# Early-fusion transformer layer on one core: V of image tokens from staged patches, the position part of V made once, the value bias added by GpSimd, a ring of two token sums

**Profiler page.** The page is one execution under the profiler, slowest core; times in us unless marked ns, Lnnn a source line. Parts: engine busy times, 40 slices in busy tenths (PEclk is TensorE's granted clock), DMA queues, the critical chain, the costliest instruction groups (busy, mean ns, idle before and its releaser), DMA issues.

```text
span 1147.1 us, 21808 instructions
## 1 busy us (share of the span) xinstructions
PE 1109.2 (97%) x8072; PEld 1098.5 (96%) x8072; DVE 890.8 (78%) x2269; ACT 540.2 (47%) x1130; POOL 468.4 (41%) x794
## 2 busy tenths in 40 slices
PE   6789999999999999999999998799999999999998
PEld 6689999999999999999999998799999999999997
DVE  5857777777777877877787654788888888888885
ACT  3233334333343333343333333666766766766752
POOL 4324333334333344433343233554544453454541
PEclk9789999999999999999999997899999999999999
DMA  5000000000000000000000000502030312303000
GB/s 165 1 1 1 1 1 2 1 1 1 1 1 1 1 1 1 1 1 1 1 1 1 1 1 10 166 29 95 29 109 19 105 56 69 109 29 95 29 26 27
DMA packets 39420, 34.29 MB, mean 30 GB/s; under 512 B 12484, under 2 KB 35220, under 8 KB 39316
## 3 DMA queue, kind: packets, MB, share of 16 engines
q1 hardware_dynamic: 39315, 32.91, 9.2%
HBM read 23.88 MB, written 9.02 MB: 29 GB/s over the span
## 4 chain that ended last, share of the span: by engine, by line
PE 91%; DVE 4%; DMA 1%; POOL 1%; SPq 1%; issue 1%; ACT 0%; DVEq 0%; ACTq 0%; POOLq 0%
PE ps L1184 43%; PE ps L1253 20%; PE ps L1417 17%; PE ps L1123 8%; DMA posb<-in_L_tok_pos 1%; PE ps L1190 1%; DVE h_lo L1002 1%; PE ps L1191 1%; DMA w_raw<-in_L_ffn_W 1%; POOL w_hi L551 1%; PE ps L1272 0%; DVE w_lo L979 0%; DVE xn L817 0%; POOL x2s L538 0%; SPq L369 0%
## 5 line engine op out<-in xcount | busy, mean ns | idle before, releaser
L1253 PE MATMUL ps<-V_hi,PT_hi 128*128 128x256 f32 (+3 forms) x648 | 184.1, 284 | 0.0
L1253 PE MATMUL ps<-V_hi,PT_lo 128*128 128x256 f32 (+3 forms) x648 | 183.9, 284 | 0.0
L1253 PE MATMUL ps<-V_lo,PT_hi 128*128 128x256 f32 (+3 forms) x648 | 183.8, 284 | 0.0
L604 ACT ACTIVATE probs<-ps,smax 128x1101 f32<-128x1101 f32 (+1 forms) x72 | 84.9, 1180 | 191.2 <-DVE smax L869 191.2
L1417 PE MATMUL ps<-w_hi,h_hi 128*128 128x256 f32 (+1 forms) x576 | 166.2, 289 | 1.5 <-DVE h_lo L1002 1.2
L1417 PE MATMUL ps<-w_hi,h_lo 128*128 128x256 f32 (+1 forms) x576 | 161.6, 281 | 0.0
L1417 PE MATMUL ps<-w_lo,h_hi 128*128 128x256 f32 (+1 forms) x576 | 161.2, 280 | 0.0
L706 ACT ACTIVATE gel<-ps,b_sb 128x384 f32<-128x384 f32 (+1 forms) x192 | 106.4, 554 | 101.9 <-PE ps L1184 83.4
L1184 PE MATMUL ps<-xT_hi,G_hi 128*128 128x368 f32 (+1 forms) x432 | 149.9, 347 | 1.3 <-DVE G_lo L854 1.3
L1002 DVE TENSOR_TENSOR h_lo<-gel,h_hi 128x384 fp32r<-128x384 f32 (+1 forms) x192 | 123.2, 685 | 27.3 <-ACT h_hi L709 27.3
L1184 PE MATMUL ps<-xT_lo,G_hi 128*128 128x368 f32 (+1 forms) x432 | 143.6, 332 | 0.0
(11 more groups left out here) (189 smaller groups left out, 2880.6 us busy)
## 6 DMA issues: line engine op xcount, KB each, us to landing
w_raw<-in_L_ffn_W SPq DMA_DIRECT2D x31, 512.0 KB, 5.5
out<-yb SPq DMA_DIRECT2D x64, 128.0 KB, 1.7
b_raw<-in_L_ffn_b SPq DMA_DIRECT2D x16, 128.0 KB, 5.9
img<-in_x SPq DMA_DIRECT2D x2, 784.0 KB, 5.3
posb<-in_L_tok_pos SPq DMA_DIRECT2D x1, 1024.0 KB, 9.0
Z<-in_txt SPq DMA_DIRECT2D x1, 616.0 KB
out<-yb SPq DMA_DIRECT2D x8, 77.0 KB
w_raw<-in_L_ffn_W SPq DMA_DIRECT2D x2, 256.0 KB, 2.9
```

Source lines behind the costliest of these rows:

```text
L604: act.activation(probs[0:r, 0:S].rearrange("p (a b) -> p a b", b=SW), scores[0:r], ACT.Exp, bias=smax[0:r, j, 2:3], scale=SCALE, accum_out ...
L1253: m = pe.matmul(ps[0:r, OB, 0:D], PT[0:kr, kt, 0:r], v_at(V, b, kt, kr), start=(n == 0), stop=(n == 3 * NT - 1))
```

**Old kernel.**

| what | value |
|---|---|
| median of three executions | 1146.95 us (1144.77 to 1150.66) |
| the profiled execution: its own time, its span | 1149.25 us, 1147.1 us |
| TensorE matmuls, share of the span | 97% |
| VectorE, ScalarE, GpSimd, share of the span | 78%, 47%, 41% |
| mean granted TensorE clock | 0.978 of 2.4 GHz |
| TensorE's share of the chain that ended last | 91% |
| busy in 90 to 610 us: TensorE, VectorE, ScalarE, GpSimd | 520.0, 410.5, 201.2, 199.9 us |
| TensorE busy in 30 to 60 us, granted clock there | 21.05 us, 0.75 |

**Computes.**

```python
patches = x.reshape(B, n, p, n, p).transpose(0, 1, 3, 2, 4).reshape(B, n * n, p * p)
h = einsum('bnd,ed->bne', patches, W) + b + pos          # 1024 image tokens
h = concatenate([h, txt], axis=1)                        # 1101 tokens x 256
xn = layernorm(h)
q, k, v = xn @ Wq.T + bq, xn @ Wk.T + bk, xn @ Wv.T + bv
mask = (q[:, :, 0] != 0) & (k[:, :, 0] != 0)             # by row
prob = where(mask, softmax(where(mask, q @ k.T / 16, -1e9)), 0)
h = h + (prob @ v) @ Wo.T + bo
x2 = layernorm(h)
logits = mean(x2, axis=1) @ Wr + br                      # routing needs the token sum of every image
# two experts by image: y = sum_k w_k * (gelu(x2 @ W1 + b1) @ W2 + b2)
h = h + layernorm(y + x2, gamma, beta)
```

**Patch.**

- V of the image tokens of images 1 to 7 is made from the patches: a patch tile (98 rows: the pixels' high and low parts), copied from `Z` to a staging tile by ScalarE, times a folded matrix `wvs`, in two matmuls a tile in place of six. The layer norm's mean is taken out by centring the folded matrix, its reciprocal root is applied as the scale of the split into `V_hi` and `V_lo`.
- The part of V that comes from the positions (`VP`) is made once, before the loop: 16 transposes of `posb`, copies to free places of `Z`, and 16 fp32 matmuls with the centred matrix; two more fp32 matmuls make its column means and two make `wvs`. GpSimd centres the matrix.
- VectorE adds `VP` to V where it added the bias. GpSimd adds the value bias, times the row mask, to the tokens: two passes over a tile behind the token sums of the step. The three columns beside V go to `info` in one operation, from which the mask is made.
- Text tiles and all of image 0 keep the six matmuls.
- `acc` holds two images; TensorE sums each over partitions in the step after its image's last, into two groups of columns of bank 1.

```diff
-        acc = sb("acc", [P, NB, D], F32, ph)
...
+        vbm = sb("vbm", [P, D], F32, ph)
...
+        VP = sb("VP", [P, NIT, VW], F32, ph)
+        pst = sb("pst", [KD, CW], F32R, ph)
+        wvs_hi = sb("wvs_hi", [KD, VW], F32R, ph)
+        wvs_lo = sb("wvs_lo", [KD, VW], F32R, ph)
         ph.close()
 
...
 
+        def from_patches(b, c, j):
+            return b > 0 and c * TC + j < NIT
+
+        def v_scale(b, c, j):
+            r = nrows(c, j)
+            return rs1[0:r, j:j + 1] if from_patches(b, c, j) else ones[0:r, 0:1]
+
+        def info_at(b, c, j, r, n):
+            i = (b % 2) * NT + c * TC + j
+            return info[0:r, i, n:n + 1]
+
+        def posT_at(T, n=1):
+            t = (1 + T // 4) * NT + T % 4
+            return Z[:, t:t + n, :].rearrange("p t d -> p (t d)")
+
+        cm = Z[:, 3 * NT:3 * NT + 2, :].rearrange("p t d -> p (t d)")[:, 0:VW]
+
+        def sum_col(h, b):
+            return ps[:, 1, 400 + h * NB + b:401 + h * NB + b]
+
         def w2_at(W, b, k):
...
-                    pool.tensor_tensor(z_at(t + j, r), z_at(t + j, r), bo_row[0:r, :], ALU.add).then_inc(zb_ready, 1)
+                    pool.tensor_tensor(z_at(t + j, r), z_at(t + j, r), bo_row[0:r, :], ALU.add).then_inc(bo_done, 1)
+
+            def add_value_bias(b, c):
+                t = b * NT + c * TC
+                for j in range(TC):
+                    r = nrows(c, j)
+                    pool.wait_ge(v_info, 3 * (t + j + 1))
+                    pool.wait_ge(bo_done, t + j + 1)
+                    if t + j:
+                        pool.wait_ge(zb_ready, t + j)
+                    pool.tensor_scalar(vbm[0:r, :], v_bias[0:r, 0:D], row_at(mask, b, c, j, r), None, ALU.mult
+                                       ).then_inc(vb_masked, 1)
+                    pool.wait_ge(vb_masked, t + j + 1)
+                    pool.tensor_tensor(z_at(t + j, r), z_at(t + j, r), vbm[0:r, :], ALU.add).then_inc(zb_ready, 1)
 
             def ln2_sum(b, c, j):
 
...
-                a = acc[0:r, bass.ds(b, 1), :].rearrange("p o d -> p (o d)")
+                wait_apart(pool, x2_done, t - b)
+                wait_apart(pool, acc_done, t)
                 pool.tensor_tensor(a, a, x2t[0:r, :], ALU.add).then_inc(acc_done, 1)
 
-            pool.wait_ge(c_zero, 9)
+            pool.wait_ge(c_zero, 8)
             pool.wait_ge(ld_rows, 16 * 3)
             pool.tensor_scalar(br_row[:], br_row[:], -1.0, None, ALU.mult).then_inc(br_neg, 1)
+            ln1_and_bo(0, 0)
+            pool.wait_ge(cm_copied, 1)
+            pool.wait_ge(su_done, 1)
+            pool.tensor_tensor(fold[:], fold[:], cm.unsqueeze(1).to_broadcast([P, DH, VW]), ALU.add).then_inc(centred, 1)
+            for c in range(1, NC):
+                ln1_and_bo(0, c)
             for c in range(NC):
-                ln1_and_bo(0, c)
+                add_value_bias(0, c)
 
             def body(b, c, has_next):
                 if has_next:
...
                 ln2_sum(b, c, 0)
                 ln2_sum(b, c, 1)
                 ln2_sum(b, c, 2)
+                if has_next:
+                    add_value_bias(b + 1, c)
 
             batches(pool, body)
 
...
-                act.activation(v_at(V_hi, b, c * TC + j, r), vf[0:r, j % 2, 0:D], ACT.Copy).then_inc(v_hi, 1)
+                act.activation(v_at(V_hi, b, c * TC + j, r), vf[0:r, j % 2, 0:D], ACT.Copy, scale=v_scale(b, c, j)
+                               ).then_inc(v_hi, 1)
+
+            def stage(b, c):
+                n = min(TC, NIT - c * TC) * P
+                act.wait_ge(v_ready, b * NT + c * TC)
+                act.activation(pst[:, 0:n], patches(b, c * CW, n), ACT.Copy).then_inc(staged, 1)
+
+            def copy_posT(s, bank):
+                act.wait_ge(vp_turned, s + 1)
+                act.activation(posT_at(2 * s, 2), ps[:, bank, :], ACT.Copy).then_inc(vp_copied, 1)
+
+            def copy_VP(s, banks):
+                act.wait_ge(vp_ready, s + 1)
+                act.activation(VP[:, 2 * s:2 * s + 2, :], ps[:, banks[0]:banks[1] + 1, 0:VW], ACT.Copy).then_inc(vp_done, 1)
 
...
             act.wait_ge(su_done, 1)
+            act.wait_ge(cm_ready, 1)
+            act.activation(cm, ps[:, 0, 0:VW], ACT.Copy, scale=-1.0 / D).then_inc(cm_copied, 1)
+            copy_posT(0, 1)
+            copy_posT(1, 2)
             for c in range(NC):
                 for j, bank in enumerate(TB):
                     split_xt(0, c, j, bank)
                 for j in range(TC):
                     split_v(0, c, j)
+                if c:
+                    copy_VP(c - 1, (AUX, OB))
+            copy_posT(2, OB)
+            copy_posT(3, T0)
             split_g(0, 0)
-            act.wait_ge(c_zero, 9)
+            act.wait_ge(c_zero, 8)
             act.wait_ge(pt_even, NPG // 2)
             act.wait_ge(pt_odd, NPG // 2)
             exp_tile(0, 0, 0)
+            copy_VP(2, (AUX, OB))
+            copy_VP(3, (T1, T2))
 
             def body(b, c, has_next):
...
                                        ps[:, TB[u], 0:CW], ACT.Copy).then_inc(t_hi, 1)
+                    if j == 0 and has_next:
+                        stage(b + 1, c)
                     if j == 1:
                         if has_next:
...
                     if T < NIT:
+                        if b:
+                            dve.wait_ge(staged, (b - 1) * NC + c + 1)
                         dve.wait_ge(h_ready, b * NIT + T + 1)
                         dve.tensor_tensor(z_at(t + j, P), at[j], posb[:, T, :], ALU.add).then_inc(h_done, 1)
...
                     dve.wait_ge(v_info, used)
                 dve.wait_ge(v_ready, t + 1)
-                dve.tensor_tensor(vf[0:r, j % 2, :], ps[0:r, bank, 0:VW], v_bias[0:r, :], ALU.add).then_inc(v_f, 1)
+                if from_patches(b, c, j):
+                    dve.wait_ge(vp_done, NIT // 2)
+                    dve.tensor_tensor(vf[0:r, j % 2, :], ps[0:r, bank, 0:VW], VP[0:r, c * TC + j, :], ALU.add
+                                      ).then_inc(v_f, 1)
+                else:
+                    dve.tensor_copy(vf[0:r, j % 2, :], ps[0:r, bank, 0:VW]).then_inc(v_f, 1)
 
             def low_v(b, c, j):
...
                 qz = q_zero[0:r, j % 2:j % 2 + 1]
-                dve.tensor_scalar(qz, vf[0:r, j % 2, D:D + 1], 0.0, None, ALU.not_equal).then_inc(v_info, 1)
-                dve.tensor_copy(row_at(c_row, b, c, j, r), vf[0:r, j % 2, D + 2:D + 3]).then_inc(v_info, 1)
+                sc = v_scale(b, c, j)
+                i = (b % 2) * NT + c * TC + j
+                dve.scalar_tensor_tensor(out=info[0:r, i, :], in0=vf[0:r, j % 2, D:D + 3], scalar=sc,
+                                         in1=v_bias[0:r, D:D + 3], op0=ALU.mult, op1=ALU.add).then_inc(v_info, 1)
                 dve.wait_ge(v_hi, t + 1)
-                dve.tensor_tensor(v_at(V_lo, b, c * TC + j, r), vf[0:r, j % 2, 0:D], v_at(V_hi, b, c * TC + j, r).bitcast(F32),
-                                  ALU.subtract).then_inc(v_lo, 1)
+                dve.scalar_tensor_tensor(out=v_at(V_lo, b, c * TC + j, r), in0=vf[0:r, j % 2, 0:D], scalar=sc,
+                                         in1=v_at(V_hi, b, c * TC + j, r).bitcast(F32), op0=ALU.mult, op1=ALU.subtract
+                                         ).then_inc(v_lo, 1)
+                dve.wait_ge(v_info, 3 * t + 1)
+                dve.tensor_scalar(qz, info_at(b, c, j, r, 0), 0.0, None, ALU.not_equal).then_inc(v_info, 1)
                 dve.wait_ge(v_info, 3 * t + 2)
-                dve.tensor_scalar(row_at(mask, b, c, j, r), vf[0:r, j % 2, D + 1:D + 2], 0.0, qz, ALU.not_equal, ALU.mult
+                dve.tensor_scalar(row_at(mask, b, c, j, r), info_at(b, c, j, r, 1), 0.0, qz, ALU.not_equal, ALU.mult
                                   ).then_inc(v_info, 1)
...
             low_g(0, 0)
+            dve.wait_ge(ws_ready, 1)
+            dve.tensor_copy(wvs_hi[:], ps[0:KD, T1, 0:VW]).then_inc(ws_hi, 1)
+            dve.wait_ge(ws_hi, 1)
+            dve.tensor_tensor(wvs_lo[:], ps[0:KD, T1, 0:VW], wvs_hi[:].bitcast(F32), ALU.subtract).then_inc(ws_done, 1)
             shift(0, 0, 0)
 
...
             def values(b, c, j, bank):
                 r = nrows(c, j)
+                if from_patches(b, c, j):
+                    pe.wait_ge(staged, (b - 1) * NC + c + 1)
+                    pe.wait_ge(ws_done, 1)
+                    p = pst[:, j * P:(j + 1) * P]
+                    pe.matmul(ps[:, bank, 0:VW], p, wvs_hi[:], start=True, stop=False)
+                    pe.matmul(ps[:, bank, 0:VW], p, wvs_lo[:], start=False, stop=True).then_inc(v_ready, 1)
+                    return
                 pe.wait_ge(xt_lo, b * NT + c * TC + j + 1)
                 three(ps[0:r, bank, 0:VW], [[xT_tile(X, b, c, j)[:, h] for h in range(DH)] for X in (xT_hi, xT_lo)],
...
                 for h in range(DH):
-                    m = pe.matmul(ps[:, h, b:b + 1], acc[:, b, h * P:(h + 1) * P], ones[:, 0:1],
```

(102 more changed lines are left out.)

**Outcome.** The edit cost 1.8% of the run time.

The changed kernel takes 1170.08 us (1166.89 to 1172.29) against 1146.01 us in the same comparison: 1.018 times the time before, interval 1.0151 to 1.021 (the two medians by themselves give 1.021). It is slower by about 2%, where 1129 us was forecast.

The account below looks back on a forecast made before the run. The prediction took TensorE to bound the attention loop, its chain running from matmul to matmul. It summed -26.9 - 2.2 + 8 + 3 = -18 us to 1129 us, range 1121 to 1140 us.

Parts of the forecast that it names:

- The saving of TensorE: Attention loop: two matmuls in place of six for V of 56 tiles take 26.9 us off TensorE's chain.
- The token sums: Last step: with the token sums' matmuls moved out of it, the 27 matmuls behind them give back 2.2 us.
- The start: Ahead of the loop: twenty more fp32 matmuls, 16 transposes and copies put 8 us on the path.
- 3 us for new waits: Loop: GpSimd's two more passes a tile just fit before the next variance; slight lateness over 21 steps costs 3 us.
- strongest way to the other side: Loop: GpSimd passes delay each root; 1.2 us waits in 21 steps cost 25 us, giving 1151 us; slower had chance 0.05.

**Why the prediction was wrong.**

**The main cause of the slowdown.** The change put 5.7 us of GpSimd passes into each step, between the token sum of its last tile and the reciprocal root for the next tiles. That closed a ring: the last tile's finish starts GpSimd's sums, the passes and the root follow, VectorE normalises with it, TensorE transposes the result and goes on to the attention of the second tile, whose finish lets VectorE go on, by way of the next scores and the exponential, to the last tile's finish of the next step. The ring takes 27.9 us, where the step before took 27.07 us and TensorE now needs 26.06 us (its step with the passes moved out of the ring). On the mean of twenty steps it is 28.21 us, because in four of them, in the profiled execution, TensorE's granted clock also fell, to 0.57 over 4 us in one of them, right behind its wait for the normalised tokens; these took 29.4 us each, 5.8 us together. Moving the same passes to the next step, between its second and third token sum, gave 1131.09 us (0.984 of the time before) in place of 1170 us; the passes alone, added to the old kernel at the change's place, gave 1.0103 times its time (1160.27 us).

**The saving of TensorE was right in kind.** The forecast said that two matmuls in place of six, for the V of 56 tiles, take 26.9 us out of the chain. With the passes out of the ring the two-matmul form was worth 22 us (1131 against 1153 us, 1.14 us a step). With them in the ring it was worth nothing: with six matmuls restored the kernel took 1167.85 us, 1.0166 times the time before, against 1.018 for the change. TensorE stood idle for 20 of 430 us in mid-loop in place of issuing those matmuls.

**The token sums were right.** Moved out of the last step, they were to give back 2.2 us there. The 27 matmuls behind them, which had taken 5.45 us, take 3.42 us. Before, the 28 one-column matmuls of the sums ran in one block of 4 us, and the granted clock in the 5.6 us behind it was 0.56 of 2.4 GHz, near the lower level of 1.2 GHz; with the sums spread over the images it is 1.00 during those 27.

**The start was right.** 8 us were forecast for the work ahead of the loop; its first transposes come at 71.12 in place of 62.79 us. Of the 8.3 us some 2.7 come back at once, which the forecast did not have: the old kernel's first step had a granted clock of 0.58 behind its wait for the first exponential, and 18 score matmuls took 4.75 us there; with position products in that wait they take 3.04 us at 1.00.

**The step that failed is the term "3 us for new waits".** In the sum it stood for some lateness of GpSimd. In its place the runs show 43 us: twenty steps of 28.21 us where TensorE needed 26.06 us, 37 us of it the ring and 5.8 us the four steps with the low clock. The stretch of twenty steps, taken from GpSimd's variance pass (the first pass of the root) to the same pass twenty steps on, grew by 22.8 us where the sum took 20 x 1.28 us off it. Two things were wrong in the term.

First, its size. The passes were put at 4.3 us a step, with the product priced by GpSimd's other pass of the same shape, 0.55 us. That one applies two operations; the product applies one, and took 0.94 us, so that the passes took 5.7 us. Written as two operations (times the mask, times 1.0) it took 0.49 us, and that alone brought the kernel from 1.018 to 0.9906 of the time before, 1138.94 us: at about the length that the forecast had assumed, the change is a gain. The Trainium skill, "GPSIMD Engine Reference", section 4.1, puts one-input operations on GpSimd at roughly line rate, and makes two-input ones about twice as slow as on VectorE. The trace agrees only in part: the two-input add took 0.74 us, where VectorE's two-input subtraction of that shape took 0.43 us in the kernel before, and the product written as two operations was faster than the add, 0.49 us; but the product with one operation, 0.94 us, was slower than it.

Second, its kind. The forecast compared the end of GpSimd's passes with the old time of the next variance and found them 0.2 us apart, less what the shorter steps would take. A lateness on a ring is not paid once: it delays the finish that starts the next round, so the step takes the ring's length, however little TensorE has to do. GpSimd took its work in the order of its program, so the root waited for passes whose result is needed an image later. In a step of the changed kernel the inputs of the variance were ready at 416.94 us, and it started at 419.29 us, right behind the last pass. The Trainium skill, "PSUM — Partial Sum Buffer", section "Engine vs sequencer instructions", calls GpSimd's queue a strict FIFO; the trace agrees, with the 2.35 us between these two times.

The account closes between the two profiled executions: the first variance in the loop is 5.7 us later, twenty steps take 22.8 us more, and from the last variance to the end it is 5.8 us less (last step's V, token sums and clock): 22.8 us between spans of 1147.1 and 1169.9 us.

**The forecast's strongest way to the other side** was this mechanism: the passes delay the root of every step, and TensorE waits for the tokens, 1151 us. It got too small a price, a wait of 1.2 us a step on top of the shortened step; the ring and the four slow steps made a step 2.15 us longer than TensorE needed.

**What to carry to other kernels.**

When work is moved to an engine with idle time, look at what stands behind it in that engine's order: here 50% busy GpSimd became the limit, because a root that the next step needs stood behind work that is needed an image later. Add up the round from a step's event to the same event of the next step through all engines; the step cannot be shorter than that, and a saving elsewhere (here 22 us of matmuls) shows only when the round is shorter than the busiest engine's work. Put passes that nobody awaits where the engine waits anyway: the same work, moved by a few lines, was 39 us.

**What the runs showed of the hardware.**

- GpSimd's `tensor_scalar` on 128 x 256 fp32 took 0.94 us with one operation and 0.49 us with two (a product with a column, and the same times 1.0); another with two column operands took 0.55 us. Why the form with one operation is the slower one was not tried.
- TensorE's granted clock was near its lower level of 1.2 GHz behind two stretches of the kernel before: behind the block of 28 one-column matmuls (0.56 in the 5.6 us that followed) and behind the 3 us wait for the first exponential (0.58 in 6.9 us). With matmuls of 260 columns in that wait the same stretch had 1.00.
- In the changed kernel it also fell in four of the twenty timed steps, to between 0.55 and 0.58 over some 4 us, each time behind TensorE's waits of the loop that were longest together (about 1.6 us idle around the root). Behind two others as long it stayed at 1.00; what decides between them was not tried. With the product as two operations, with the passes alone and with six matmuls, where TensorE idled 4 to 6 us from 180 to 610 us in place of 20 us, it did not fall in the loop.
